# A gated two-layer block on one core: the order of attention's turn, PSUM operands in the routing, and second-layer weights loaded during attention

## The chip, the core and the metric

One core of a Trainium2 chip runs the whole program. The metric is the device time of one execution in microseconds (us), lower is better. The engines are named as in the profile: PE (TensorE matmuls; PEld its weight loads), DVE (VectorE), ACT (ScalarE), POOL (GpSimd) and SP (SyncE, which here only starts DMAs). A name with q behind it (PEq, SPq) is that engine's sequencer.

## What is computed

Eight sequences of 256 tokens, 256 features each, pass four gated additions. `ctx` has 77 rows in each sequence. All matrices are float32.

```
x = x + tanh(g_xattn[0]) * align(ctx_1024, layernorm(x))      # dynamic time warping, 8 batches
x = x + tanh(g_ffn[0])   * quantized_mlp(layernorm(x))        # 256 -> 1024 -> 256
x = x + tanh(g_xattn[1]) * attention(layernorm(x), ctx_1024)  # 12 heads of 64, 77 keys
x = x + tanh(g_ffn[1])   * experts(layernorm(x))              # 8 experts, the best 2 for each token

attention: q = layernorm(layernorm(x) @ Wq), k = layernorm(kv @ Wk), v = kv @ Wv
           softmax(q k / 8) v @ Wo + bo
experts:   gate = softmax(x @ Wg + bg); top 2; softmax of the two;
           sum over the two of p * (relu(x @ W1[e] + b1[e]) @ W2[e] + b2[e])
```

## The kernel before

The program runs in stages, each of them a block in which every engine has its own instruction list. The stages are `align`, `ffn`, `attention`, `route` and `experts`. The change touches the last three. The 2048 tokens are 16 tiles of 128.

**How a stage is ordered.** `pipeline(engine, stages, count, head)` (L821) writes out turns. In turn k the engine runs each entry (stage, lag) of its list, in the list's order, for tile k - lag. A lag is the number of turns that a tile's step comes after its first step, and an engine never runs out of order. So the position in the list decides what an engine does while it would otherwise wait. Turns 10 to 13 of DVE, ACT and POOL in attention are a hardware loop of two turns in the body; all others, and all of PE's, are written out. `wait(q["name"], n)` waits until the step `name` has been done n times; `.then_inc` counts it.

**Attention** (L1177 to L1562). PE's list is turn_p(0) (transposes of six heads' probabilities, L1434), query (x @ Wq, 4 matmuls of 384 columns, L1399), turn_p(1), scores (L1420), values(0) and values(1) (L1456), turn_x (L1366), turn_y (L1375), logits (the gate's scores, L1388), output (@ Wo, L1445) and turn_q (transposes of the query, L1409). Each f32 matmul appears twice in the trace. ACT copies results out of PSUM: copy_p(0) and copy_p(1) (L1337) behind turn_p(0) and turn_p(1), copy_o (L1344), copy_x (L1316), copy_y (L1350), exponent (L1330) and copy_q (L1324). turn_p(0) and turn_p(1) write the same two PSUM banks. DVE's list is stats (bn_stats and bn_aggr of x, L1477 and L1480), query_stats (L1491, L1494), norm (L1485), norm_y (L1549), query_norm (L1499), shift (maximum and subtraction, L1507 and L1510), divide (sum L1519, reciprocal L1522, multiplication L1524), add_out (L1530), keep_logits (L1558), add_x (L1534) and stats_y (L1540, L1543). POOL turns variances into reciprocal square roots (rstd, rstd_q, rstd_y) and copies the next keys. Of the waits these matter here:

```
turn_p(n), tile t:  wait(q["pn"], t + 1)                       # divide of this tile
query, tile t:      wait(q["qn"], t); wait(q["o1"], t - 4); wait(q["lg"], t - 6)
logits, output:     wait(q["qn"], ...) of the tile that query wrote last   # they share its bank
```

`o1` is counted by add_out, `lg` by keep_logits: query, output and logits share PSUM bank 2, so the query of a turn waits for the add_out and keep_logits of the turn before.

**Routing** (`route`, L1565 to L1809). A chain of small DVE operations computes for each token and choice a slot (L1773) and a lane (L1775). Then come three large ones: the one-hot table of slots (L1777, 32 x 39 elements in each partition), its products with four values for the first 16 columns (L1782, 2496 elements), and the one-hot of lanes (L1786, 4096 elements). POOL computes the products of the other 16 columns (L1641, 2496 elements). PE multiplies the 32 pairs (L1676), and DVE reads the sums (L1800 on), which give each slot its tokens. While this runs, SP loads W2 of all eight experts (8 DMAs of 1024 KB, L1620) into the region `late`, which attention used until then.

**Experts** (`experts`, L1812 to L1969). For each of 39 slots of 128 tokens, SP loads W1 of the slot's expert (1024 KB, L1851) into one of two buffers in the region `early`, POOL gathers the rows of y by an indirect DMA (L1873), PE transposes them (L1910), ACT copies them (L1894), PE runs layer1 (L1920) and layer2 (L1932), DVE adds biases and weighs, and POOL adds the rows to the output by an indirect DMA (L1882).

## Time and profile before

| what | us |
|---|---|
| three runs | 877.04, 879.69, 881.41 |
| median | 879.69 |
| the profiled execution | 880.77 |
| its span in the profile | 879.0 |
| attention in that span | 305 to 539 |
| routing | 539 to 571 |
| experts, with the copy to the output | 571 to 879 |

| engine | busy us | share of the span |
|---|---|---|
| PE | 668.2 | 76% |
| PEld | 536.6 | 61% |
| DVE | 535.4 | 61% |
| ACT | 321.7 | 37% |
| POOL | 311.8 | 35% |

The span is what the profile shows of the execution, 1.8 us less than its time. The shares are means over five stages with different limits, so each part of the change has to be read in its own stage.

### The profile page before, as it was taken

To read this page: it belongs to the slowest core of one execution; us is meant where nothing else is said; L and a number is where in the kernel's file an instruction comes from. 1 tells how busy PE (TensorE), PEld (TensorE's weight loads), DVE (VectorE), ACT (ScalarE), POOL (GpSimd) and SP (SyncE) were. 2 spreads that over 40 slices of the span, in tenths; PEclk is the share of its full clock that TensorE was granted. 3 is DMA by queue.
4 is the path that set the end of the run, shared out by engine and by line. 5 is a ranking of instruction groups with operands and counts; after the bars stand their busy time and mean duration, and the time that the engine had idled before them with its cause. 6 is when DMAs were issued, how large, how long until landed. Compare 5 with 4: busy or idle time off the path is not lost. (4 is left out here: it accounts for less than half of the span.)

```text
span 879.0 us, 14468 instructions
## 1 busy us (share of the span) xinstructions
PE 668.2 (76%) x4080; PEld 536.6 (61%) x4087; DVE 535.4 (61%) x1508; ACT 321.7 (37%) x609; POOL 311.8 (35%) x442
## 2 busy tenths in 40 slices
PE   4529963556565467899999874269999999999993
PEld 3414542223333245677778763169999999999992
DVE  4689988899997436688777744723333333333331
ACT  5675652578789424455455530000000000000000
POOL 5110000396788421221222110324444444444421
PEclk9958975556765569899999995579999999999997
DMA  6513213200000010000000004766666666666644
GB/s 216 141 21 48 42 24 115 53 1 1 0 1 1 1 50 1 7 25 25 19 26 25 25 31 157 250 215 169 186 180 183 183 177 183 180 178 180 180 121 112
DMA packets 64381, 81.99 MB, mean 93 GB/s; under 512 B 27993, under 2 KB 51497, under 8 KB 64137
## 3 DMA queue, kind: packets, MB, share of 16 engines
q1 hardware_dynamic: 54102, 64.85, 23.7%
q0 software_dynamic: 8448, 13.91, 8.3%
q10 hardware_dynamic: 1779, 2.60, 0.9%
q8 instruction: 25, 0.41, 0.2%
q14 instruction: 27, 0.22, 0.1%
HBM read 69.99 MB, written 13.46 MB: 95 GB/s over the span
## 5 line engine op out<-in xcount | busy, mean ns | idle before, releaser
L1920 PEld LDWEIGHTS banks<-arena,early 128*128 128x128 f32 x1248 | 146.8, 194 | 4.4 <-issue 2.5
L1920 PE MATMUL banks<-arena,early 128*128 128x128 f32 x1248 | 147.3, 277 | 1.9 <-DVE arena L1954 1.3
L1932 PE MATMUL banks<-late,arena 128*128 x624 | 141.2, 379 | 0.8 <-DVE arena L1962 0.8
L1932 PEld LDWEIGHTS banks<-late,arena 128*128 128x128 f32 x624 | 115.5, 190 | 15.3 <-issue 1.2
L1894 ACT ACTIVATE arena<-banks 128x256 f32<-128x256 f32 x39 | 14.9, 383 | 289.6 <-PE banks L1910 289.6
L1954 DVE TENSOR_TENSOR arena<-banks,arena 128x1024 f32<-128x1024 f32 x39 | 47.8, 1225 | 115.4 <-PE banks L1920 115.4
L1882 POOL DMA_INDIRECT sum_dram<-arena x39 | 62.0, 1591 | 27.9 <-POOL arena L1880 27.9
L1873 POOL DMA_INDIRECT arena<-y_dram,arena x39 | 51.1, 1309 | 27.7 <-POOL arena L1871 27.7
L1962 DVE TENSOR_TENSOR arena<-banks,keep 128x256 f32<-128x256 f32 x39 | 16.6, 425 | 68.2 <-PE banks L1932 68.2
L1399 PE MATMUL banks<-late,arena 128*128 128x384 f32 x128 | 52.1, 558 | 1.0 <-ACT arena L1316 1.0
L1445 PE MATMUL banks<-late,arena 128*128 128x256 f32 x192 | 47.8, 401 | 0.0
L1297 POOL TENSOR_SCALAR keep<-keep 128x1 f32<-128x1 f32 x16 | 3.5, 218 | 116.9 <-DVE keep L1543 98.2
L639 PE MATMUL banks<-late,arena 128*77 128x384 f32 x128 | 44.9, 506 | 0.0
L1880 POOL COPY arena<-arena 128x1 uint32 (+1 forms) x39 | 7.1, 182 | 98.5 <-DVE arena L1966 98.5
L1324 ACT ACTIVATE arena<-banks,late 128x128 f32<-128x128 f32 x96 | 35.1, 460 | 15.1 <-PE banks L1409 15.1
L1434 PE MATMUL banks<-keep,arena 128*77 128x128 f32 x192 | 27.9, 283 | 15.8 <-DVE arena L1524 11.2
L1445 PEld LDWEIGHTS banks<-late,arena 128*128 128x128 f32 x192 | 37.0, 199 | 4.8
L1010 PE MATMUL banks<-keep,late 77*128 77x256 f32 (+1 forms) x32 | 16.4, 608 | 30.1 <-DVE banks L1158 21.0
L1337 ACT ACTIVATE arena<-banks 77x768 f32<-77x768 f32 x32 | 25.8, 807 | 36.6 <-PE banks L1434 36.6
L941 POOL TENSOR_TENSOR arena<-arena 128x1024 f32<-128x1024 f32 x16 | 37.7, 2359 | 3.4 <-DVE arena L1136 3.3
L815 DVE SCALAR_TENSOR_TENSOR arena<-keep,arena,early 8x256 f32<-8x256 f32 x76 | 36.0, 473 | 4.3 <-DMA early<-jump_dram 1.7
L1491 DVE BATCH_NORM_STATS2 arena<-banks 128x6 f32<-128x384 f32 x32 | 16.5, 557 | 36.2 <-PE banks L1399 36.1
(293 smaller groups left out, 1382.5 us busy)
## 6 DMA issues: line engine op xcount, KB each, us to landing
early<-in_L_ffn_W_dram SPq DMA_DIRECT2D x39, 1024.0 KB, 6.7
late<-in_L_ffn_W_dram SPq DMA_DIRECT2D x8, 1024.0 KB, 11.9
sum_dram<-keep SPq DMA_DIRECT2D x17, 128.0 KB
keep<-in_x_dram SPq DMA_DIRECT2D x4, 512.0 KB, 10.0
arena<-in_L_ffn_w_dram POOLq DMA_DIRECT2D x2, 1024.0 KB, 7.2
y_dram<-keep SPq DMA_DIRECT2D x16, 128.0 KB
out_dram<-sum_dram SPq DMA_DIRECT2D x4, 512.0 KB, 5.5
keep<-in_L_ffn_b_dram SPq DMA_DIRECT2D x1, 1024.0 KB, 5.0
```

What stands on the lines that cost most here:

```text
L639: mm = pe.matmul(m.bank(bank + n)[0:S, 0, 0:INNER // 2], kvT[:, b, k, :], w[:, k, n * INNER // 2:(n + 1) * INNER // 2], start=(k == 0), st ...
L815: dve.scalar_tensor_tensor(hopjunk, m.iota[0:B, :], path[:, i + 1:i + 2], djump_b[:, i, :], ALU.is_le, ALU.mult, accum_out=path[:, i:i + 1 ...
L941: pool.tensor_tensor(w[p], w[p], g2, ALU.mult).then_inc(q["n2"], 1)
L1324: cp = act.activation(qT[p][:, i * P:(i + 1) * P], t_ps[:, i // 3, i % 3 * P:(i % 3 + 1) * P], ACT.Identity, bias=m.qb[:, i:i + 1], scale= ...
L1399: mm = pe.matmul(q_ps[:, n, :], hT[:, k * P:(k + 1) * P], wq[:, k, n * HALF:(n + 1) * HALF], start=(k == 0), stop=(k == KD - 1))
L1434: mm = pe.transpose(p_ps[0:S, i // 3, i % 3 * P:(i % 3 + 1) * P], prob[p][:, j * S:(j + 1) * S], m.ident)
L1445: mm = pe.matmul(m.bank(2)[:, 0, 0:D], oT[p][:, i * P:(i + 1) * P], wo[:, i, :], start=(i == 0), stop=(i == PAIRS - 1))
L1873: pool.indirect_dma_start(xs[p], None, m.y_dram, bass.IndirectOffsetOnAxis(ap=col[p], axis=0))\
L1882: pool.indirect_dma_start(m.sum_dram, bass.IndirectOffsetOnAxis(ap=dest[p], axis=0), result[p], None, compute_op=ALU.add).then_inc(added[p ...
L1920: mm = pe.matmul(h_ps[:, j, :], w1[p][:, k, j * P:(j + 1) * P], xT[:, k * P:(k + 1) * P], start=(k == 0), stop=(k == KD - 1))
L1932: mm = pe.matmul(m.bank(5)[:, 0, 0:D], hT[p][:, k * P:(k + 1) * P], w2[:, bass.ds(of[2], 1), k, :].rearrange("p e d -> p (e d)"), start=(k ...
L1954: dve.tensor_tensor(hT[p].rearrange("p (k j) -> p k j", k=HT), h_ps, b1.to_broadcast([P, HT, P]), ALU.add).then_inc(q["b"], 1)
```

## The change

1. In attention PE's list begins with query, and turn_p(1) comes after scores. DVE's divide is split into sum_up, invert and divide, with add_out and keep_logits between them. bn_aggr is split from bn_stats (gather, gather_y, query_gather), the statistics of x go to the end of the turn, and norm goes ahead of query_gather. POOL's rstd goes behind rstd_q and next_keys.
2. In the routing the slots, the lanes and the values of the first 16 columns are put into PSUM bank 0; the one-hot of lanes is written in two halves, with the products between them; PE's matmuls start after the first half.
3. W2 is loaded at the start of attention into `early`, W1 of the first slot at the start of the routing, and the W1 buffers are in `late`.

```diff
@@ attention, SP, after the gate's loads @@
+            for e in range(NE):
+                sp.dma_start(m.early.tensor[:, e * HT * D:(e + 1) * HT * D].rearrange("p (k d) -> p k d", k=HT),
+                             a["L1_ffn_W2"][e].rearrange("(k p) d -> p k d", p=P)).then_inc(m.ld_w2, 16)
...
-            pipeline(pool, [(rstd, 0), (rstd_q, 2), (next_keys, 3), (rstd_y, 6)], TILES, HEAD)
+            pipeline(pool, [(rstd_q, 2), (next_keys, 3), (rstd, 0), (rstd_y, 6)], TILES, HEAD)
...
-            pipeline(pe, [(turn_p(0), 5), (query, 2), (turn_p(1), 5), (scores, 3), (values(0), 5), (values(1), 5),
+            pipeline(pe, [(query, 2), (turn_p(0), 5), (scores, 3), (turn_p(1), 5), (values(0), 5), (values(1), 5),
...
-            pipeline(dve, [(stats, 0), (query_stats, 2), (norm, 1), (norm_y, 7), (query_norm, 2), (shift, 3), (divide, 4),
-                           (add_out, 6), (keep_logits, 8), (add_x, 6), (stats_y, 6)], TILES, HEAD)
+            pipeline(dve, [(query_stats, 2), (norm, 1), (query_gather, 2), (norm_y, 7), (query_norm, 2), (shift, 3),
+                           (sum_up, 4), (add_out, 6), (invert, 4), (keep_logits, 8), (divide, 4), (add_x, 6),
+                           (stats, 0), (stats_y, 6), (gather, 0), (gather_y, 6)], TILES, HEAD)
...
+    slot_ps, lane_ps = (m.bank(0)[:, 0, n * COPIES:(n + 1) * COPIES] for n in range(2))
+    row_ps = m.bank(0)[:, 0, 128:128 + TILES * (PARTS - 1)].rearrange("p (n v) -> p n v", v=PARTS - 1)
...
@@ route, SP @@
-            for e in range(NE):
-                sp.dma_start(m.late.tensor[:, e * HT * D:(e + 1) * HT * D].rearrange("p (k d) -> p k d", k=HT),
-                             a["L1_ffn_W2"][e].rearrange("(k p) d -> p k d", p=P)).then_inc(m.ld_w2[e], 16)
+            sp.dma_start(m.w1[0], a["L1_ffn_W1"][0].rearrange("(k p) h -> p k h", p=P)).then_inc(m.ld_w1[0], 16)
...
@@ route, PE @@
                 if n == TILES:
                     pe.wait_ge(q["half"], 1)
+                    pe.wait_ge(q["onehot"], 4)
...
@@ route, DVE @@
+            dve.wait_ge(q["split"], 6)
+            dve.tensor_copy(row_ps, row[:, 0:TILES]).then_inc(q["split"], 1)
...
+            def on_lane(n):
+                copies = slice(n * TILES, (n + 1) * TILES)
+                dve.tensor_tensor(onlane[:, copies], m.iota[:, 0:P].unsqueeze(1).to_broadcast([P, TILES, P]),
+                                  lane_ps[:, copies].unsqueeze(2).to_broadcast([P, TILES, P]),
+                                  ALU.is_equal).then_inc(q["onehot"], 1)
+            on_lane(0)
...
-                              row[:, 0:TILES].unsqueeze(3).to_broadcast([P, TILES, PARTS - 1, SLOTS]), ALU.mult)\
+                              row_ps.unsqueeze(3).to_broadcast([P, TILES, PARTS - 1, SLOTS]), ALU.mult)\
                .then_inc(q["onehot"], 1)
-            dve.tensor_tensor(onlane, m.iota[:, 0:P].unsqueeze(1).to_broadcast([P, COPIES, P]),
-                              lane.rearrange("p c t -> p (c t)").unsqueeze(2).to_broadcast([P, COPIES, P]),
-                              ALU.is_equal).then_inc(q["onehot"], 1)
+            on_lane(1)
...
@@ experts, PE, layer2 @@
-                if isinstance(s, int) and s < NE:
-                    wait(m.ld_w2[s], 16)
+                if isinstance(s, int) and s == 0:
+                    wait(m.ld_w2, 16 * NE)
```

PE in attention, from the output of one full turn to the values of the next, before (a row is an instruction with its line, its operands' regions and its shape):

```order
L1445 MATMUL banks<-late,arena 128x256 x6
L1409 MATMUL banks<-keep,arena 128x128 x6
L1434 MATMUL banks<-keep,arena 77x128 x6
L1399 MATMUL banks<-late,arena 128x384 x4
L1434 MATMUL banks<-keep,arena 77x128 x6
L1420 MATMUL banks<-arena 128x154 x6
L1456 MATMUL banks<-arena,late 64x128 x12
```

and changed:

```order
L1449 MATMUL banks<-late,arena 128x256 x6
L1413 MATMUL banks<-keep,arena 128x128 x6
L1403 MATMUL banks<-late,arena 128x384 x4
L1438 MATMUL banks<-keep,arena 77x128 x6
L1424 MATMUL banks<-arena 128x154 x6
L1438 MATMUL banks<-keep,arena 77x128 x6
L1460 MATMUL banks<-arena,late 64x128 x12
```

The query (384 columns) now follows the transposes of the query before it directly, and both sets of probability transposes come after it, with the scores between them.

DVE in attention, from the subtraction of a full turn to the next turn's query statistics, before (924 columns are the 12 x 77 scores, 128x8 the gate's logits):

```order
L1510 TENSOR_TENSOR arena<-banks,arena 128x924
L1519 TENSOR_REDUCE arena<-arena 128x12
L1522 RECIPROCAL arena<-arena 128x12
L1524 TENSOR_TENSOR arena<-arena 128x924
L1530 TENSOR_TENSOR keep<-banks,late 128x256
L1558 TENSOR_TENSOR keep<-banks,keep 128x8
L1534 SCALAR_TENSOR_TENSOR keep<-keep 128x256
L1540 BN_STATS keep<-keep 128x6
L1543 BN_AGGR keep<-keep 128x2
L1477 BN_STATS arena<-keep 128x6
L1480 BN_AGGR arena<-arena 128x2
L1491 BN_STATS arena<-banks 128x6 x2
```

and changed:

```order
L1518 TENSOR_TENSOR arena<-banks,arena 128x924
L1527 TENSOR_REDUCE arena<-arena 128x12
L1543 TENSOR_TENSOR keep<-banks,late 128x256
L1532 RECIPROCAL arena<-arena 128x12
L1573 TENSOR_TENSOR keep<-banks,keep 128x8
L1537 TENSOR_TENSOR arena<-arena 128x924
L1547 SCALAR_TENSOR_TENSOR keep<-keep 128x256
L1481 BN_STATS arena<-keep 128x6
L1553 BN_STATS keep<-keep 128x6
L1486 BN_AGGR arena<-arena 128x2
L1558 BN_AGGR keep<-keep 128x2
L1497 BN_STATS arena<-banks 128x6 x2
```

add_out (128x256 from banks) and keep_logits (128x8) now stand ahead of the multiplication of 924 columns.

DVE in the routing, the large operations, before and changed:

```order
L1777 TENSOR_TENSOR arena<-keep,arena 128x32x39
L1782 TENSOR_TENSOR arena<-arena 128x16x156
L1786 TENSOR_TENSOR arena<-keep,arena 128x4096
L1790 TENSOR_TENSOR arena<-keep,arena 128x273
```

```order
L1799 TENSOR_TENSOR arena<-keep,banks 128x32x39
L1805 TENSOR_TENSOR arena<-keep,banks 128x2048
L1812 TENSOR_TENSOR arena<-arena,banks 128x16x156
L1805 TENSOR_TENSOR arena<-keep,banks 128x2048
L1818 TENSOR_TENSOR arena<-keep,arena 128x273
```

Each of the large operations now has one operand in PSUM (banks), and the products come between the two halves of the one-hot of lanes.

## Rows read from the trace of the kernel before

**Rows 1.** The page, TensorE's granted clock in 40 slices of 22 us

```profile
PEclk9958975556765569899999995579999999999997
```

**Rows 2.** Timeline of a written-out turn: start, duration, engine, line, [idle before]

```profile
391.98 2.75 PE L1399 MATMUL banks<-late,arena 128*128 128x384 f32 x8
...
394.56 0.82 PE L1434 MATMUL banks<-keep,arena 128*77 128x128 f32 x6
394.76 1.03 DVE L1491 BATCH_NORM_STATS2 arena<-banks 128x6 f32<-128x384 f32 x2 [1.49 <-PE banks L1399]
395.22 1.74 PE L1420 MATMUL banks<-arena 128*128 128x154 f32 x12
395.42 0.81 ACT L1337 ACTIVATE arena<-banks 77x768 f32<-77x768 f32 x1 [1.39 <-PE banks L1434]
...
396.89 1.53 PE L1456 MATMUL banks<-arena,late 77*64 77x128 f32 x24
...
399.21 2.84 PE L1445 MATMUL banks<-late,arena 128*128 128x256 f32 x12
399.24 1.12 DVE L1510 TENSOR_TENSOR arena<-banks,arena 128x924 f32<-128x924 f32 x1
...
401.42 0.23 DVE L1522 RECIPROCAL arena<-arena 128x12 f32<-128x12 f32 x1
401.68 1.12 DVE L1524 TENSOR_TENSOR arena<-arena 128x924 f32<-128x924 f32 x1
...
402.72 0.42 DVE L1530 TENSOR_TENSOR keep<-banks,late 128x256 f32<-128x256 f32 x1
...
402.85 0.88 PE L1434 MATMUL banks<-keep,arena 128*77 128x128 f32 x6
403.05 0.16 DVE L1558 TENSOR_TENSOR keep<-banks,keep 128x8 f32<-128x8 f32 x1
```

**Rows 3.** Timeline, the next turn's first PE work (DVE in its loop)

```profile
415.08 0.88 PE L1434 MATMUL banks<-keep,arena 128*77 128x128 f32 x6 [0.75 <-DVE arena L1524]
```

**Rows 4.** Timeline, the first turn with probabilities (turn 5), PE

```profile
340.75 0.88 PE L1434 MATMUL banks<-keep,arena 128*77 128x128 f32 x6 [3.93 <-DVE arena L1524]
341.47 4.44 PE L1399 MATMUL banks<-late,arena 128*128 128x384 f32 x8
```

**Rows 5.** Groups by line, DVE: norm

```profile
L1485 DVE TENSOR_SCALAR arena<-keep,arena 128x256 f32<-128x256 f32 (+1 forms) x16 | 6.1, 383 | 1.0 <-POOL arena L1280 1.0
```

**Rows 6.** Timeline, the end of attention, PE: turn_p(0) of turn 20, output of turn 21

```profile
515.74 0.82 PE L1434 MATMUL banks<-keep,arena 128*77 128x128 f32 x6
...
527.89 5.46 PE L1445 MATMUL banks<-late,arena 128*128 128x256 f32 x12
```

**Rows 7.** Timeline of the routing's large operations

```profile
552.84 2.76 DVE L1782 TENSOR_TENSOR arena<-arena 128x2496 f16<-128x2496 f16 x1
552.89 6.95 POOL L1641 TENSOR_TENSOR arena<-arena 128x2496 f16<-128x2496 f16 x1 [12.25 <-DVE arena L1777]
555.52 8.61 DVE L1786 TENSOR_TENSOR arena<-keep,arena 128x4096 f16<-128x4096 f32 x1
...
564.18 4.41 PE L1676 MATMUL banks<-arena 128*128 128x195 f16 x32 [16.74 <-DVE arena L1786]
...
568.63 0.20 DVE L1800 CAST arena<-banks 128x39 uint32<-128x39 f32 x1 [3.46 <-PE banks L1676]
```

**Rows 8.** Busy time by stretch, the last three columns are PEclk, DMA share, GB/s

```profile
556.00:560.00 4.00, 0.00 (x0) 0.00 (x0) 4.00 (x1) 0.00 (x0) 3.85 (x1) 0.50 1.10 348
```

**Rows 9.** Timeline, the start of the experts

```profile
571.05 1.15 POOL L1873 DMA_INDIRECT arena<-y_dram,arena  x1 [0.63 <-POOL arena L1871]
...
576.52 0.69 PE L1910 MATMUL banks<-keep,arena 128*128 128x128 f32 x2 [7.93 <-DMA arena<-y_dram,arena]
...
577.77 5.34 PE L1920 MATMUL banks<-arena,early 128*128 128x128 f32 x32 [0.56 <-ACT arena L1894]
```

**Rows 10.** One line, POOL's indirect DMA to the output: issue to landing

```profile
DMA to landing us min/median/max: 3.7/3.9/4.6
```

More of the change, by code:

```diff
@@ L1477, in stats, with gather @@
                 dve.bn_stats(st[p], work(t)).then_inc(q["st"], 1)
+            def gather(t, p):
                 wait(q["st"], t + 1, alone=True)
@@ L1512, in shift, with sum_up @@
                                   .to_broadcast([P, 2, 6, S]), ALU.subtract).then_inc(q["sub"], 1)
-            def divide(t, p):
+            def sum_up(t, p):
                 rows = prob[p].rearrange("p (h s) -> p h s", s=S)
@@ L1519, in divide, with invert @@
                 dve.tensor_reduce(total, rows, AX.X, ALU.add).then_inc(q["total"], 1)
+            def invert(t, p):
                 wait(q["total"], t + 1)
@@ L1522, in divide @@
                 dve.reciprocal(rden, total).then_inc(q["rden"], 1)
+            def divide(t, p):
+                rows = prob[p].rearrange("p (h s) -> p h s", s=S)
                 wait(q["rden"], t + 1)
@@ L1572, in route @@
     arena = m.arena
+    m.w1 = [m.late.take(P, KD * HID, at=p * KD * HID).rearrange("p (k h) -> p k h", k=KD) for p in range(2)]
     m.token = arena.take(P, SLOTS + 1, U32, at=0)
@@ L1591, in route @@
     tokens = arena.take(P, TILES)
-    where, slot, lane = (arena.take(P, COPIES).rearrange("p (c t) -> p c t", c=2) for _ in range(3))
+    where, slot = (arena.take(P, COPIES).rearrange("p (c t) -> p c t", c=2) for _ in range(2))
+    slot_ps, lane_ps = (m.bank(0)[:, 0, n * COPIES:(n + 1) * COPIES] for n in range(2))
     onlane = arena.take(P, COPIES * P, F16).rearrange("p (n j) -> p n j", n=COPIES)
@@ L1823, in experts @@
     xT, hT = arena.take(P, D), pair(HT * P)
-    w1 = [m.early.take(P, KD * HID, at=p * KD * HID).rearrange("p (k h) -> p k h", k=KD) for p in range(2)]
-    w2 = m.late.tensor[:, :].rearrange("p (e k d) -> p e k d", e=NE, k=HT)
+    w1 = m.w1
+    w2 = m.early.tensor[:, :].rearrange("p (e k d) -> p e k d", e=NE, k=HT)
     q = {n: sem(n) for n in "col dest xT xTc H b hT Y biased res".split()}
     ld = [sem(f"ld_rows{p}") for p in range(2)]
-    ld_w1 = [sem(f"ld_w1_{p}") for p in range(2)]
+    ld_w1 = m.ld_w1
     added = [sem(f"added{p}") for p in range(2)]
@@ L1925, in layer2 @@
             def layer2(s, p):
[L1927 to L1928 removed]
+                if isinstance(s, int) and s == 0:
+                    wait(m.ld_w2, 16 * NE)
                 wait(q["hT"], s + 1)
@@ L1978, in build @@
         m.ld_attn = ctx.enter_context(nc.semaphore("ld_attn"))
-        m.ld_w2 = [ctx.enter_context(nc.semaphore(f"ld_w2_{e}")) for e in range(NE)]
+        m.ld_w1 = [ctx.enter_context(nc.semaphore(f"ld_w1_{p}")) for p in range(2)]
+        m.ld_w2 = ctx.enter_context(nc.semaphore("ld_w2"))
         before = nc.snapshot_sems()
```

13 lines of the change are left out of this document (9 added, 4 removed).

## The prediction

> **What bounds the kernel now.** I read the page first, for how busy PE is and at what clock, and then the timeline of each stage that the change touches. The granted clock falls in the slices between 308 and 330 us, and again between 527 and 593 us, around the routing; between 374 and 527 us it is 0.9 or more [rows 1]. The experts stage is not changed inside, and after its first slot PE works there without a pause, so it keeps its length.
>
> In attention one turn is a loop through two engines. PE starts the query at 391.98; DVE takes its statistics at 394.76 after 1.49 us of idling, and its work up to the end of the multiplication by the reciprocal, at 402.80, fills 8.04 us. The transposes of the probabilities wait for exactly that (402.85), and the next query stands behind them, 0.72 us later [rows 2, 4]. So the period is 402.85 + 0.72 - 391.98 = 11.59 us although neither engine is full. Where DVE runs its hardware loop the turn takes 415.08 - 402.85 = 12.23 us and PE idles 0.75 us for the same multiplication [rows 2, 3]. At the start it is worse: in turn 5 PE idles 3.93 us for it, and then runs the query in 4.44 us in place of 2.75, at a lower clock [rows 2, 4].
>
> In the routing three large operations run one after another, although they are on two engines. DVE's products take 2.76 us from 552.84. POOL's start at 552.89, yet end only at 559.84. DVE's one-hot of 4096 columns takes 8.61 us from 555.52; at the rate of the products (2.76 us for 2496 elements, 1.1 ns each) it would take 4.5 [rows 7]. The missing 4.1 us is the time until POOL ended (559.84 - 555.52 = 4.32). I read it as one engine holding something that the other needs, in turns: DVE, POOL (4.3 us), DVE. PE starts only behind all of it, at 564.18, and needs 4.41 us; DVE goes on at 568.63.
>
> **The change, part by part.** The sum is made against the profiled execution (880.77 us), and is moved to the median, 1.08 us lower, at the end.
>
> *Routing.* All large DVE operations get one operand from PSUM. Before, the products began at 552.84, right behind the table. Now a copy of the 16 x 4 values is added (0.2 to 0.25, as the small reciprocal [rows 2]), so the first half of the one-hot starts at about 553.05 and takes half of 8.61 - 4.32, thus 2.15: 555.2. The products take 2.76: 558.0. The second half ends at 560.2. PE starts at 558.05 with 16 of its 32 matmuls, half of 4.41 is 2.2, thus until 560.3, and the other 16 until 562.5, since POOL, unhindered from 553.1, needs 4.3 and is done by 557.5. DVE reads the sums at 562.6 in place of 568.63: **6.0 us saved**. The small operations of DVE that then stand behind the second half are done before PE is. All rests on DVE and POOL no longer excluding each other. The Trainium skill (SBUF — State Buffer, Who interferes with whom) says that a VectorE instruction with two SBUF inputs shares a read interface with GpSimd, and one with at most one does not; by it the 6.0 stands in full, and without it only the overlap of PE is left (the first rival). A price against the change: the subtraction with an operand in banks takes 1.12 us for 924 columns, the multiplication with both in SBUF 1.12 as well [rows 2], so PSUM operands cost nothing here. The Trainium skill (VectorE: DVE Perf Modes, the TRN2 errata) puts a PSUM source at 120 cycles against 58 for each instruction; by it five operations would give back 0.3 us, but the rows show none of it.
>
> *Attention, full turns.* The query no longer waits for the multiplication, but a new loop closes. The query needs add_out and keep_logits of the turn before, which wait for the output. From the output's start: 2.84 until its end, 0.04 to DVE, add_out 0.33, invert 0.26, keep_logits 0.16, about 0.1 back to PE: 3.73. From the query's start to the output's: 399.21 - 391.98 = 7.23, and 0.66 for turn_p(0), which now stands in between (394.56 to 395.22): 7.89. Further, values(1) needs ACT's copy of turn_p(1)'s result, which had the scores in front of it before. It is there 0.82 + 0.04 + 0.81 + about 0.15 = 1.82 after turn_p(1) starts, and PE arrives after 0.66 + 0.73 = 1.39, so it waits 0.43 [all rows 2]. The period is 3.73 + 7.89 + 0.43 = **12.05 us**. DVE's own work in a turn is about 10.5 (11.59 less the 1.49 idle, and the short waits between bn_stats and bn_aggr gone), so it idles some 1.4 at add_out, in front of which it has nothing else. Thus a full turn is longer than the 11.59 before, and only the four loop turns gain a little.
>
> *Attention, start.* In turns 2 to 4 query_stats to query_norm is the path, and norm (0.38 [rows 5]) now stands in it: +0.4 each, thus about +1.0 (some of it falls in a wait for ACT). In turn 5 the query starts right behind turn_q, at 336.8 + 1.2 = 338.0, not at 341.47, and full clock is likely since the 3.93 of idle is gone: 2.75. The first divide ends at 341.6 (340.7 before, +0.9). PE then needs 6.9 until the next query: turn_p(0), scores, turn_p(1), values, turn_x and turn_q by their spacings 5.5, the copy of 0.43, and 0.95 for ACT's copy ahead of turn_q. So turn 6 starts its query at 348.55, turn 7 (no turn_y, no logits yet) 11.2 later, turn 8 11.4, turn 9 12.05: 383.2, where it was 391.98 [rows 2]. **8.8 us ahead.**
>
> *Attention, end.* Eight more full turns bring turn 17's query to 383.2 + 8 x 12.05 = 479.6. Without queries turn_p(0) is the first of a turn again, and now add_out and keep_logits stand ahead of its multiplication: output's end, 0.04, 0.33, 0.26, 0.2, 1.12, 0.05, thus 2.0 us of idle in each of turns 19 and 20, and 1.3 in turn 18. Turn 17's output starts at 487.6 and ends at 490.5; the turns' first transposes then start at 492.5, 503.2 and 513.1 (each 5.1 from the transposes to the output at the least, 5.9 with scores). Turn 20's was 515.74 before [rows 6]. From there nothing differs. **Attention gains 2.6 us**, between a head of 8.8 and what full turns and end give back.
>
> *Weights.* 8 MB at 348 GB/s [rows 8] are 24 us of saturated DMA, moved from the routing to attention's first turns. No step waits there for a DMA; SP's own stores come from turn 6 on, 50 us later, and in the routing small DVE and PE work ran beside the same load. I take 0; the bounds are 0 and 1.5 (the first gather below, slowed by loads). The first gather takes 576.52 - 571.05 = 5.47 us beside two W1 loads, and indirect DMAs to the output land in 3.9 [rows 9, 10]. Now one W1 load runs beside it. Bounds 0 and 1.6; I take **1.0**. W1 of slot 0 itself was not waited for: PE began 0.1 to 0.2 after ACT's copy. The cost of waiting for all of W2 at slot 0 is nothing, since it landed 200 us before.
>
> Sum: 6.0 + 2.6 + 1.0 = 9.6, thus 871.2 on the profiled execution and **870.1 us** beside the median of 879.69. About 0.5% (4.4 us) is what a measurement of this kernel can tell from no change, so faster means below 875.3.
>
> **Rivals.**
> (a) *The one-hot is slow by itself*, 8.61 / 4096 = 2.1 ns an element, whatever POOL does. For it: no row shows the operation alone. Against it: the surplus equals POOL's rest to 0.2 us. The halves would take 4.3 each, the second ends at 564.5, PE at 566.7: 2.0 saved in place of 6.0, **874.1 us**. Chance 0.10.
> (b) *The clock falls at attention's end or start.* The idle of 2.0 in two turns running, each with a second pause of 1, may be enough for a lower clock; an output at it takes 5.46 in place of 2.84 [rows 2, 6]. One such output takes away the 2.6, a slow query in turn 6 (+1.7) more: **873 to 875.5 us**. Chance 0.20.
> (c) *The full turn is shorter than 12.05*, if PE or DVE hands over faster or the copy wait hides: at 11.6 nine turns give 4.0 more, **866 us**. Chance 0.15.
> (d) *Slower: the new waits bring the clock down in full turns.* PE would pause twice in each, 0.43 and about 0.35. Against it: with 0.75 in one piece the clock stays up [rows 1, 3]. At the low clock query and output alone take 4.44 - 2.75 + 5.46 - 2.84 = 4.3 us more in a turn [rows 2, 4, 6]. Two such turns cancel most of the 9.6, three make it 883.0, and from four on, **887 us**, it is measurably slower. Chance 0.04.
> My forecast has the remaining 0.51.
>
> **Numbers.** Below 865 lies part of (c) with the gather's best bound; above 875.5 the tail of (b), (a) with a lost 2.6, and (d). The range is 865.0 to 875.5. Faster: 0.51 + 0.15 + most of (b) 0.17 + (a) 0.07 = 0.90; slower 0.04; same 0.06.
>
> **What would show it.** In the changed profile: DVE's halves of 2048 columns about 2.2 us each while POOL's products, beside them, take 4.3; DVE reading the sums some 6 us nearer to the routing's start; in attention the query right behind turn_q in turn 5; query to query 12.0 to 12.1 in full turns, with PE idle ahead of the query for keep_logits and ahead of values(1) for ACT, and DVE idle ahead of add_out; turn_p(0) behind idle of 2 us in turns 19 and 20. It is wrong if the halves take 4.3, if the period is 11.6 or 13, or if attention is not 1 to 4 us shorter.

## The result, and the profile after

The changed kernel takes 874.92 us (median of 5 executions, 873.58 to 877.46), the kernel before 880.98 beside it: ratio 0.9947 with a 95% interval of 0.9927 to 0.9968, so 4.7 us faster (2.9 to 6.4). The two medians by themselves lie 6.1 us apart, inside that interval. Repeated later on another occasion the ratio was 0.9943 (0.9920 to 0.9966). The forecast was 870.1, 9.6 us faster. The time lies in the range and on the forecast side, but about half of the gain is missing.

The profiled execution took 877.46 us (span 875.7, against 879.0 before). It is the slowest of the five; a faster one of the same program is read below. The page's granted clock in 40 slices, to be held against [rows 1]:

```profile
PEclk9958975566667569999999956589999999999997
```

A slice is 21.9 us. The run of nines now ends with the 23rd slice, at 503 us, where it ended with the 24th, at 527: the low clock at attention's end comes one slice, or two turns, earlier.

The timeline of a full turn, PE and DVE, from query to query (start, duration, engine, line; in brackets the idle time before and what ended it), against [rows 2]:

```profile
381.46 2.82 PE L1403 MATMUL banks<-late,arena 128*128 128x384 f32 x8
...
384.11 0.82 PE L1438 MATMUL banks<-keep,arena 128*77 128x128 f32 x6
...
387.10 1.84 PE L1460 MATMUL banks<-arena,late 77*64 77x128 f32 x24
...
389.73 2.84 PE L1449 MATMUL banks<-late,arena 128*128 128x256 f32 x12
...
392.60 0.42 DVE L1543 TENSOR_TENSOR keep<-banks,late 128x256 f32<-128x256 f32 x1 [1.51 <-PE banks L1449]
392.94 0.22 DVE L1532 RECIPROCAL arena<-arena 128x12 f32<-128x12 f32 x1
393.08 0.10 DVE L1573 TENSOR_TENSOR keep<-banks,keep 128x8 f32<-128x8 f32 x1
393.20 1.12 DVE L1537 TENSOR_TENSOR arena<-arena 128x924 f32<-128x924 f32 x1
...
393.33 1.53 PE L1403 MATMUL banks<-late,arena 128*128 128x384 f32 x4
```

The loop is the one that was forecast: DVE idles 1.51 for the output, then add_out, the reciprocal and keep_logits, and 0.15 behind keep_logits' end the next query starts. The turn takes 393.33 - 381.46 = 11.87 us. Eight of them lead to turn 17's query at 476.43.

The end of attention, PE alone:

```profile
499.75 0.88 PE L1438 MATMUL banks<-keep,arena 128*77 128x128 f32 x6 [1.81 <-DVE arena L1537]
501.62 1.11 PE L1438 MATMUL banks<-keep,arena 128*77 128x128 f32 x6 [0.99 <-ACT arena L1341]
502.66 2.83 PE L1460 MATMUL banks<-arena,late 77*64 77x128 f32 x24
...
506.62 5.47 PE L1449 MATMUL banks<-late,arena 128*128 128x256 f32 x12
513.89 0.88 PE L1438 MATMUL banks<-keep,arena 128*77 128x128 f32 x6 [1.81 <-DVE arena L1537]
515.76 1.53 PE L1438 MATMUL banks<-keep,arena 128*77 128x128 f32 x6 [0.99 <-ACT arena L1341]
...
521.18 5.20 PE L1449 MATMUL banks<-late,arena 128*128 128x256 f32 x12
529.50 0.69 PE L1379 MATMUL banks<-keep 128*128 128x128 f32 x2 [3.12 <-DVE keep L1564]
...
542.24 0.34 PE L1676 MATMUL banks<-keep 64*128 64x64 f32 x1 [0.53 <-PEq L1237]
```

These are turns 19, 20 and 21 and the start of the routing. In turns 19 and 20 turn_p(0) waits 1.81 us for the multiplication by the reciprocal, and turn_p(1) 0.99 for ACT. And behind each such pair the work is slow: values 2.83 in place of 1.84, the output 5.47 and 5.20 in place of 2.84. The clock fell twice. The granted clock was 0.50 from 502.2 to 512.0, was 1.00 again by 512.5 (turn 20's first transposes take 0.88), and was 0.51 from 515.6 to 525.5. Before, it fell only ahead of turn 21's output [rows 6], although turn 18 had a pause of 1.80 us, 0.37 us of idle ahead of the transposes in front of it:

```profile
500.77 0.85 PE L1434 MATMUL banks<-keep,arena 128*77 128x128 f32 x6 [1.80 <-ACT arena L1337]
```

The routing of the changed kernel starts at 542.24, where it was 539.59.

The routing's large operations, against [rows 7]:

```profile
554.24 1.45 DVE L1799 TENSOR_TENSOR arena<-keep,banks 128x1248 f16<-128x1248 f32 x1
555.61 2.28 DVE L1805 TENSOR_TENSOR arena<-keep,banks 128x2048 f16<-128x2048 f32 x1
555.84 4.39 POOL L1658 TENSOR_TENSOR arena<-arena 128x2496 f16<-128x2496 f16 x1 [12.54 <-DVE arena L1799]
557.80 2.75 DVE L1812 TENSOR_TENSOR arena<-arena,banks 128x2496 f16<-128x2496 f16 x1
560.47 2.28 DVE L1805 TENSOR_TENSOR arena<-keep,banks 128x2048 f16<-128x2048 f32 x1
560.61 4.29 PE L1694 MATMUL banks<-arena 128*128 128x195 f16 x32 [10.51 <-DVE arena L1812]
...
564.93 0.20 DVE L1828 CAST arena<-banks 128x39 uint32<-128x39 f32 x1 [1.14 <-PE banks L1694]
567.36 1.15 POOL L1903 DMA_INDIRECT arena<-y_dram,arena  x1 [0.63 <-POOL arena L1901]
...
573.11 0.69 PE L1940 MATMUL banks<-keep,arena 128*128 128x128 f32 x2 [8.21 <-DMA arena<-y_dram,arena]
...
574.36 0.55 PE L1950 MATMUL banks<-arena,late 128*128 128x128 f32 x1 [0.56 <-ACT arena L1924]
```

POOL's products take 4.39 us in place of 6.95, the one-hot of lanes 2.28 + 2.28 in place of 8.61, and DVE's and POOL's work overlap. From the routing's first transposes to DVE's reading of the sums it is 564.93 - 542.24 = 22.69 us, where it was 568.63 - 539.59 = 29.04. The gather takes 573.11 - 567.36 = 5.75, against 5.47 [rows 9]. The sum of the stages is +2.65 - 6.35 + 0.28, and -0.19 for a first layer1 of 5.15 in place of 5.34: -3.6 us, where the spans differ by 3.3.

So the routing gave what was forecast, and the rest of the forecast (2.6 in attention, 1.0 at the gather) did not come. What remains to be explained is attention's end and, smaller, the gather.

### The profile page after: what moved, and what is told of

Its sections match the earlier page's. It is cut to its first block and busy times, and to the rows that moved or that the text cites. A ratio compares the mean times of both kernels' runs of the same rounds, so it can differ in the third digit from the quotient of the medians.

```text
span 875.7 us, 14471 instructions
## 1 busy us (share of the span) xinstructions
PE 674.6 (77%) x4086; PEld 539.9 (62%) x4087; DVE 526.7 (60%) x1510; ACT 322.2 (37%) x609; POOL 307.6 (35%) x442
## 5 line engine op out<-in xcount | busy, mean ns | idle before, releaser
L1950 PEld LDWEIGHTS banks<-arena,late 128*128 128x128 f32 x1248 | 146.7, 193 | 4.4 <-issue 2.5
L1950 PE MATMUL banks<-arena,late 128*128 128x128 f32 x1248 | 147.1, 277 | 1.9 <-DVE arena L1984 1.3
L1962 PE MATMUL banks<-early,arena 128*128 x624 | 141.2, 379 | 0.8 <-DVE arena L1992 0.8
L1962 PEld LDWEIGHTS banks<-early,arena 128*128 128x128 f32 x624 | 115.5, 190 | 15.3 <-issue 1.2
L1903 POOL DMA_INDIRECT arena<-y_dram,arena x39 | 49.3, 1265 | 27.7 <-POOL arena L1901 27.7
L1449 PE MATMUL banks<-late,arena 128*128 128x256 f32 x192 | 52.8, 432 | 0.0
L1403 PE MATMUL banks<-late,arena 128*128 128x384 f32 x128 | 48.9, 529 | 2.2 <-ACT arena L1320 1.2
L1449 PEld LDWEIGHTS banks<-late,arena 128*128 128x128 f32 x192 | 40.4, 218 | 6.0
L1010 PE MATMUL banks<-keep,late 77*128 77x256 f32 (+1 forms) x32 | 16.4, 609 | 30.8 <-DVE banks L1158 21.7
L941 POOL TENSOR_TENSOR arena<-arena 128x1024 f32<-128x1024 f32 x16 | 37.8, 2360 | 3.8 <-DVE arena L1136 3.7
L946 POOL TENSOR_TENSOR arena<-arena 128x1024 f32<-128x1024 f32 x16 | 37.7, 2356 | 0.1
L1281 POOL TENSOR_SCALAR arena<-arena 128x1 f32<-128x1 f32 x16 | 3.1, 191 | 97.4 <-DVE arena L1486 70.9
L1403 PEld LDWEIGHTS banks<-late,arena 128*128 128x128 f32 x128 | 25.1, 206 | 19.7 <-issue 6.7
## 6 DMA issues: line engine op xcount, KB each, us to landing
keep<-in_x_dram SPq DMA_DIRECT2D x4, 512.0 KB, 10.0
out_dram<-sum_dram SPq DMA_DIRECT2D x4, 512.0 KB, 5.9
```

What stands on the lines that cost most here:

```text
L941: pool.tensor_tensor(w[p], w[p], g2, ALU.mult).then_inc(q["n2"], 1)
L946: pool.tensor_tensor(w[p], w[p], c2, ALU.add).then_inc(q["h2"], 1)
L1403: mm = pe.matmul(q_ps[:, n, :], hT[:, k * P:(k + 1) * P], wq[:, k, n * HALF:(n + 1) * HALF], start=(k == 0), stop=(k == KD - 1))
L1449: mm = pe.matmul(m.bank(2)[:, 0, 0:D], oT[p][:, i * P:(i + 1) * P], wo[:, i, :], start=(i == 0), stop=(i == PAIRS - 1))
L1903: pool.indirect_dma_start(xs[p], None, m.y_dram, bass.IndirectOffsetOnAxis(ap=col[p], axis=0))\
L1950: mm = pe.matmul(h_ps[:, j, :], w1[p][:, k, j * P:(j + 1) * P], xT[:, k * P:(k + 1) * P], start=(k == 0), stop=(k == KD - 1))
```

## The experiments

Theory: the idle of 1.8 us ahead of turn_p(0) in turns 19 and 20, which DVE's new order makes, lets the clock fall two turns earlier; without it attention would end well ahead of the kernel before. Rival: something else brings the clock down there (the power or the total work so far), or the idle alone costs the time.

**DVE's order in the last turns.** From turn 17 on DVE divides ahead of add_out:

```diff
-def pipeline(eng, stages, count, head):
+def pipeline(eng, stages, count, head, last=None, since=99):
-        for stage, lag in stages:
+        for stage, lag in (last if k >= since else stages):
...
-                           (stats, 0), (stats_y, 6), (gather, 0), (gather_y, 6)], TILES, HEAD)
+                           (stats, 0), (stats_y, 6), (gather, 0), (gather_y, 6)], TILES, HEAD,
+                     [(query_stats, 2), (norm, 1), (query_gather, 2), (norm_y, 7), (query_norm, 2), (shift, 3),
+                      (sum_up, 4), (invert, 4), (divide, 4), (add_out, 6), (keep_logits, 8), (add_x, 6),
+                      (stats, 0), (stats_y, 6), (gather, 0), (gather_y, 6)], 17)
```

> The changed kernel, with one edit: from turn 17 of attention on (where no query is left that the order would serve) DVE does sum_up, invert, divide and only then add_out and keep_logits. Theory (the idle ahead of turn_p(0) in turns 19 and 20 is what the order costs at the end, and it lets TensorE's clock fall): turn 19 starts its transposes 1.9 us earlier than in the changed kernel (at 497.8), turn 20 7.7 later (505.5, not 513.9), the outputs of turns 19 and 20 take 2.84 us, not 5.47 and 5.20, and attention ends 12 to 13 us earlier, so the time is 862 to 864 us on the scale where the changed kernel has 875. Rival (the clock falls at this point whatever DVE's order is, as it did one turn later before): only the 1.8 us of idle in each of two turns go, 3 to 4 us in all, and the outputs still take over 5 us.

Measured: 866.35 us against 880.35 before, ratio 0.9837 (0.9819 to 0.9855). The timeline of its end, PE:

```profile
498.73 0.82 PE L1438 MATMUL banks<-keep,arena 128*77 128x128 f32 x6
...
503.74 2.84 PE L1449 MATMUL banks<-late,arena 128*128 128x256 f32 x12
506.41 0.82 PE L1438 MATMUL banks<-keep,arena 128*77 128x128 f32 x6
...
511.41 2.84 PE L1449 MATMUL banks<-late,arena 128*128 128x256 f32 x12
...
518.56 5.30 PE L1449 MATMUL banks<-late,arena 128*128 128x256 f32 x12
...
530.18 0.34 PE L1679 MATMUL banks<-keep 64*128 64x64 f32 x1 [0.53 <-PEq L1237]
```

The idle of 1.81 is gone, outputs take 2.84 until turn 21, and the routing starts at 530.18, 12.1 us earlier than in the changed kernel. The time is some 2 us above the 862 to 864 expected: the first PE work after attention is slower here (the 32 matmuls of the routing 5.41 in place of 4.29, the first layer1 5.99 in place of 5.15).

**Filling the idle.** This tells the clock from the idle itself: DVE's order stays as changed, and PE gets 14 more matmuls ahead of turn_p(0) in turns 19 and 20.

```diff
+            def fill(t, p):
+                if t >= 14:
+                    wait(q["sub"], TILES)
+                    for _ in range(14):
+                        pe.matmul(m.bank(0)[:, 0, 0:P], m.ident, m.ident, start=True, stop=True)
-            pipeline(pe, [(query, 2), (turn_p(0), 5), (scores, 3), (turn_p(1), 5), (values(0), 5), (values(1), 5),
+            pipeline(pe, [(query, 2), (fill, 5), (turn_p(0), 5), (scores, 3), (turn_p(1), 5), (values(0), 5), (values(1), 5),
```

> The changed kernel, with DVE's order as it is, and 14 extra 128x128 f32 matmuls of the identity into the unused bank 0 ahead of turn_p(0) in each of turns 19 and 20 (their results are never read). They add no work to the path, they fill PE's idle of 1.8 us. Theory (the clock falls because PE idles): the waits stay, but the outputs of turns 19 and 20 take 2.84 us; turn 20 starts at 509.5 in place of 513.9, and attention ends about 8.9 us earlier: 866 us where the changed kernel has 875. Rival (the clock falls for another reason, or the fill is too little): outputs over 5 us, time 875 or more.

Measured: 871.47 us, ratio 0.9902 (0.9873 to 0.9931).

```profile
498.00 3.29 PE L1470 MATMUL banks<-keep 128*128 128x128 f32 x28
501.12 0.82 PE L1438 MATMUL banks<-keep,arena 128*77 128x128 f32 x6
...
506.13 2.84 PE L1449 MATMUL banks<-late,arena 128*128 128x256 f32 x12
508.80 3.29 PE L1470 MATMUL banks<-keep 128*128 128x128 f32 x28
511.93 0.82 PE L1438 MATMUL banks<-keep,arena 128*77 128x128 f32 x6
...
516.93 2.84 PE L1449 MATMUL banks<-late,arena 128*128 128x256 f32 x12
```

The extra matmuls took 3.29 us, more than the idle of 1.8, and so delayed each of the two turns. Nevertheless both outputs take 2.84, and the routing starts at 535.44, 6.8 us ahead of the changed kernel. Useless work in the pause saves time, so most of the cost is the clock's, not the pause's. And with more work the clock stays up, so neither the power nor the total work so far brings it down here.

The size was missed by 5 us: I had expected 866 us, and fillers that add nothing to the path. From the output's end to turn_p(0) it is now 2.95 us in place of 1.80, so the two turns start 1.15 us later each. By the ratios (0.9902 against 0.9947) the fillers save 4.0 us of the changed kernel's time; with the 2.3 us that they add themselves, the clock costs some 6.3 us at the median. That is a rough estimate: each ratio is known to 0.2 or 0.3%, and the PE work behind attention varies too.

**The changed kernel once more**, on the same occasion as the three kernels under Combinations and the last one under The gather.

> The changed kernel itself, beside the others on one chip, so that they are compared with it and not only with the kernel before. Expected as measured: ratio 0.9947, 875.5 us. By the theory that the low clock at attention's end has no fixed length it may be up to 4 us off from one execution to the next: outputs at 5.2 to 5.5 in two turns (19, 20), or in one only as in the run with the old routing.

Measured: 873.60 us (ten executions, 872.09 to 880.03), ratio 0.9943 (0.9920 to 0.9966). The one profiled took 872.09, the least of the ten, 5.4 us less than the profile above, of the same program. Busy time by stretch, of the first profile and of this one (length, then PE, PEld, DVE, ACT, POOL busy; the last three columns are the granted clock, DMA share and GB/s):

```profile
499.70:512.10 12.40, 11.34 (x54) 8.89 (x54) 2.44 (x5) 2.70 (x4) 0.79 (x2) 0.60 0.07 22
513.80:526.40 12.60, 11.50 (x54) 9.31 (x54) 1.46 (x5) 2.70 (x4) 0.78 (x2) 0.59 0.06 21
```

```profile
498.90:509.70 10.80, 9.80 (x54) 8.01 (x54) 2.39 (x5) 2.70 (x4) 0.78 (x2) 0.68 0.08 26
511.50:519.50 8.00, 6.82 (x54) 5.39 (x54) 1.43 (x5) 2.70 (x4) 0.78 (x2) 1.00 0.10 34
```

The rows are turns 19 and 20, from turn_p(0) to the output's end, the same 54 matmuls each time. At the full granted clock they take 7.9 us, at 0.6 (mostly at the lower level, 1.2 GHz) 12.4 to 12.5. So the low clock cost 4.4 + 4.6 = 9.0 us in the first profile, and 10.8 - 7.9 = 2.9 in this one. Here it came back within turn 19's output, which took 4.01 us (the granted clock is 1.00 from 508.5 on), and behind turn 20's pauses, again 1.81 and 0.99, it did not fall. The other profiles with add_out ahead of the division show the same two cases: one fall, 2.9 us, in the kernel with the old routing and in the one with DVE's and POOL's lists alone; two falls, 9 us, in the one that holds W1 back. Which case the executions without a profile were is not shown.

The stages of this execution against those before: attention +4.3 us (0.8 of it from an earlier start), the routing 23.81 in place of 29.04, the gather 5.44 in place of 5.47, the first layer1 6.07 in place of 5.34. That makes 8.8 us, where the spans differ by 8.7. So here attention gave more than forecast, and what was missing was lost at the routing's matmuls (5.41 us), at layer1 and at the gather. The Trainium skill (TensorE: Matmul & The Clock Gate, What's actually happening) says of a kernel's start that the number of matmuls at the low clock varies from run to run; here the time at the low clock varies from run to run in the middle of a kernel too (9.0 and 2.9 us lost).

**The parts of the change, one by one.** The routing alone, on the kernel before (W2 is still loaded in the routing):

> The kernel before with the routing alone rewritten (operands in PSUM, one-hot in two halves, PE after the first half); W2 is still loaded in the routing, attention is the old one. Theory (DVE and POOL excluded each other): routing start to DVE's read of the sums 22.7 us, not 29.0, the products on POOL 4.4 us beside DVE's first half of 2.3 us; the time 6.3 us below the kernel before. If the load of W2 beside it slowed these operations, the gain would be smaller, and the halves longer than 2.3 us. The gather at the start of the experts again takes 5.5 us or a little more, since W1's two loads stand beside it.

Measured: 875.45 us against 880.35, ratio 0.9939 (0.9919 to 0.9959), 4.9 us where 6.3 were expected. The halves take 2.28 and POOL's products 4.39 even beside W2's load:

```profile
553.39 4.39 POOL L1643 TENSOR_TENSOR arena<-arena 128x2496 f16<-128x2496 f16 x1 [12.54 <-DVE arena L1784]
```

POOL's own operands are the same as before. The 6.95 - 4.39 = 2.56 us that it no longer needs are about the 2.71 for which DVE's products, with both operands in SBUF, ran beside it [rows 7]. The routing lasts 23.8 us instead of 29.04, because the 32 matmuls took 5.41 in place of 4.41, and the first layer1 took 6.17 in place of 5.34. Thus 29.04 - 23.8 + 1.0 = 6.2 us were gained ahead of the matmuls, and 1.0 + 0.8 in the profiled execution went back to PE at a lower clock.

The changed kernel with the old routing:

> The changed kernel with the old routing (operands in SBUF, one one-hot of 4096 columns), attention and weight loads as changed. Theory: the three large operations again run one after another, DVE's read of the sums is 29.0 us behind the routing's start, and the time is 6.3 us above the changed kernel's and 2 to 3 us above that of the kernel before. Rival (part of the changed kernel's 6.3 us comes from W2's load having left the routing): less than 5 us above the changed kernel.

Measured: 878.66 us, ratio 0.9977 (0.9968 to 0.9987). In its profile the clock was low in turn 19 only (output 4.17, turn 20's 2.84), and the routing starts at 537.71. All of the change but the routing is worth 1.7 us (880.35 - 878.66), with what attention's end loses. I had expected 6.3 us above the changed kernel. By the ratios it is 2.6 to 3.0, below the 5 that my rival named (part of the gain comes from W2's load having left the routing). That rival falls all the same: the old routing takes 24.60 us up to its 32 matmuls here without the load (537.71 to 562.31) and 24.59 with it. A part of what makes the difference small is the PE work behind: the 32 matmuls and the first layer1 take 4.29 + 5.24 here and 5.41 + 6.07 in the second profile of the changed kernel.

W2's and W1's loads alone, in the kernel before:

> The kernel before with the weights alone moved: W2 loaded at the start of attention, W1 of slot 0 at the start of the routing, lists and routing as before. Theory (no transfer was waited for, so nothing is gained or lost): within 1.5 us of the kernel before; attention's first turns, 305 to 330, and the routing's 29.0 us unchanged; gather to transposes 5.5 to 5.7 us. Rival (8 MB in attention's first turns delay its first steps, or its code): attention's query of turn 2 or 3 more than 0.5 us later against its start.

Measured: 880.85 us against 879.98, ratio 1.0001 (0.9989 to 1.0013). Nothing is gained or lost beyond 1.2 us. The first transposes of the experts come 5.30 us behind the gather, beside one load of W1 in place of two (5.47 before).

PE's list alone, in the kernel before:

```diff
-            pipeline(pe, [(turn_p(0), 5), (query, 2), (turn_p(1), 5), (scores, 3), (values(0), 5), (values(1), 5),
+            pipeline(pe, [(query, 2), (turn_p(0), 5), (scores, 3), (turn_p(1), 5), (values(0), 5), (values(1), 5),
```

> The kernel before with PE's list in attention alone changed (query first, turn_p(1) behind the scores). Theory (the gain in attention comes from PE's list; add_out ahead of the multiplication is what closes the slower loop and costs the end): the query of turn 9 starts near 381.5 as in the changed kernel, full turns take about 11.75 us because DVE does the multiplication while it would wait for the output, the last turns have no idle of 1.8 us and the clock stays up until the output of turn 20, attention ends at about 528 in place of 539.6 (before) and 542.2 (changed), and the time is 11 us below the kernel before. Rival (the two lists need each other, since query must wait for add_out behind the multiplication): full turns of 12 us or more and attention no shorter than 536.

Measured: 870.65 us against 879.98, ratio 0.9888 (0.9866 to 0.9909). One line of the diff gives 9.3 us between the medians (11 expected), where the whole change gives 6.0 counted in the same way. Turn 9's query starts at 381.29, and full turns take 11.82; in DVE's loop the query waits 0.36 for keep_logits, and they take 12.1. In the last turns PE does not idle ahead of turn_p(0), since DVE divides before add_out as it always did, and turn 20's output takes 2.84. The routing starts at 527.90:

```profile
527.90 0.34 PE L1659 MATMUL banks<-keep 64*128 64x64 f32 x1 [0.89 <-PEq L1237]
```

DVE's and POOL's lists alone:

> The kernel before with DVE's and POOL's lists in attention alone changed. PE's transposes again stand ahead of the query, and wait for a multiplication that now waits for the output. Theory: the loop is output 2.84, add_out, invert and keep_logits 0.84, multiplication 1.12, turn_p(0) and query to output 7.9, 12.8 us a full turn; with about nine full turns and two to three last ones that idle 1.8 us, 10 to 14 us slower than the kernel before, about 892. Rival (interleaving the statistics gives DVE more than the order costs): not slower than before.

Measured: 896.34 us, ratio 1.0195 (1.0135 to 1.0255), 16.4 us slower, more than the 10 to 14 expected. PE and DVE in its full turn:

```profile
400.69 2.84 PE L1445 MATMUL banks<-late,arena 128*128 128x256 f32 x12
...
403.56 0.42 DVE L1539 TENSOR_TENSOR keep<-banks,late 128x256 f32<-128x256 f32 x1 [0.54 <-PE banks L1445]
403.90 0.22 DVE L1528 RECIPROCAL arena<-arena 128x12 f32<-128x12 f32 x1
404.04 0.10 DVE L1569 TENSOR_TENSOR keep<-banks,keep 128x8 f32<-128x8 f32 x1
404.15 1.12 DVE L1533 TENSOR_TENSOR arena<-arena 128x924 f32<-128x924 f32 x1
...
405.33 0.88 PE L1434 MATMUL banks<-keep,arena 128*77 128x128 f32 x6 [1.15 <-DVE arena L1533]
406.05 1.13 PE L1399 MATMUL banks<-late,arena 128*128 128x384 f32 x3
```

With turn_p(0) still first on PE, the output's end, add_out, the reciprocal, keep_logits and the multiplication stand one behind the other in every turn: PE idles 1.15 us in each, and the turn takes 12.59. That is what the end of the changed kernel does, where there is no query left to put in front.

**Combinations.** The change without DVE's and POOL's new lists in attention:

> The change without the new lists of DVE and POOL in attention: PE's list, the new routing and the weights' loads stay. If the effects add up, it is 9.3 us (PE's list alone) + 4.9 (the routing alone) + 0.1 (the weights) below the kernel before: ratio 0.984, 866 us, and better than the changed kernel by 9. Rival: the gain of the routing needs a clock that is up, and comes out as 6.35 in the trace here: 864.5. Other rival: the interleaved statistics are needed beside the new routing (there is no path for it that I see), and it stays at 870. In the trace: full turns 11.8, turn 20's output 2.84, routing starts at 527 to 529, and takes 22.7 to 23.8.

Measured: 863.57 us against 879.58, ratio 0.9813 (0.9796 to 0.9829), 16.0 us less than before, and 10.0 less than the changed kernel on the same chip (873.60). The routing starts at 527.80 and takes 22.8 us. The sum of the parts is 9.3 + 4.9 = 14.2 (the weights give nothing; the expectation counted 0.1 for them). The 1.8 us more are within the intervals of the three ratios, so they are not shown to be real. In the profiles its 32 matmuls took 4.42 and its first layer1 5.40, where they took 5.41 and 6.17 with the routing alone.

The change with the division ahead of add_out in all turns, and the statistics interleaved:

```diff
-                           (sum_up, 4), (add_out, 6), (invert, 4), (keep_logits, 8), (divide, 4), (add_x, 6),
+                           (sum_up, 4), (invert, 4), (divide, 4), (add_out, 6), (keep_logits, 8), (add_x, 6),
```

> The change with DVE's list of attention altered in one point: sum_up, invert and divide stand together ahead of add_out and keep_logits in all turns; the statistics stay interleaved. It tells apart which part of DVE's list costs. If add_out ahead of the division alone is at fault (idle of 1.8 us in turns 19 and 20, low clock), the clock stays up as with PE's list alone, and the interleaved statistics save DVE about 0.3 in the turns of its hardware loop (12.1 to 11.8): routing starts at 525 to 528, time 863 to 866, at or below the run without DVE's new lists. Rival: the interleaved statistics cost too (norm behind query_stats, gather late: the kernel with DVE's lists alone was 16 us slower): full turns of 12.2 or more, the time 868 or more.

Measured: 866.37 us, ratio 0.9847 (0.9831 to 0.9864), as much as with the last turns' order alone (866.35). Its loop turns take 11.95 to 12.29, 12.1 on average as with DVE's old list, so the interleaved statistics do not bring the 0.3 that I expected of them; in the changed kernel, which differs in that order alone, these turns take 11.87. Of the 10.0 us that separate the changed kernel from the one with DVE's old list, add_out ahead of the division thus costs 7.2 (873.60 - 866.37), and the interleaved statistics with POOL's list the other 2.8. The routing starts at 528.61, and its 32 matmuls take 5.41. In the profiles those 2.8 are 2.4, 0.8 of it in attention and 1.6 in the two slower pieces of PE work behind it (5.41 + 6.05 against 4.42 + 5.40). The granted clock rose at about 549.3 us in the faster kernel, within its 32 matmuls, and at about 552.7 in the slower one, behind them. Why is open.

**The gather.** In the changed kernel SP's load of W1 for slot 1 waits for slot 0's transposes, so that nothing runs beside the first gather:

```diff
+                if isinstance(s, int) and s == 1:
+                    wait(q["xT"], 1)
                 wait(q["H"], s - 1, alone=True)
```

> The changed kernel, with SP's load of W1 for slot 1 held until the first gather has landed and been transposed, so that no other transfer runs beside the gather. Theory (the gather takes its own time, and the loads beside it cost nothing): 5.3 to 5.8 us from its issue to PE's transposes as before, and no change in the time. Rival (my estimate of 1.0 us for less traffic was right in kind, one load is as bad as two): 4 us or less.

One execution, 875.3 us, too few to compare its time. Its timeline:

```profile
566.14 1.15 POOL L1905 DMA_INDIRECT arena<-y_dram,arena  x1 [0.63 <-POOL arena L1903]
...
569.09 0.69 PE L1942 MATMUL banks<-keep,arena 128*128 128x128 f32 x2 [5.41 <-DMA arena<-y_dram,arena]
...
570.34 6.49 PE L1952 MATMUL banks<-arena,late 128*128 128x128 f32 x32 [0.57 <-ACT arena L1926]
```

The gather takes 2.95 us in place of 5.75. Over all the profiles it took 5.30 to 5.75 us beside one load and 5.47 to 5.59 beside two, so one W1 load beside it costs 2.3 to 2.8 us, as much as two; the changed kernel moves 351 GB/s in the middle of it (569 to 572 us). I had expected the gather's own time to be the larger part; that fell. But layer1 then takes 6.49 in place of 5.15, and 1.3 of the 2.8 are lost again. The clock is at 0.50 at its start in both; here it stays there until about 576.0, 5.6 us into layer1, in the changed kernel until about 577.2, 2.8 us into it. The Trainium skill (DMA: Bandwidth & Descriptors, Queues, rings and completion order) says that each DMA engine goes round its queues by whole packets; with that a gather waits behind the packets of one load as behind those of two, and the trace agrees (5.75 and 5.47).

The same wait on top of the best kernel:

> The kernel without DVE's and POOL's new lists in attention, and in the experts SP's load of W1 for slot 1 waits for slot 0's transposes. Theory: the gather beside no load takes 3.0 in place of 5.75 us, of which a layer 1 at a lower clock gives back about 1.3, so 1.0 to 1.5 us below the run without the wait, about 864.7. Rival: the clock gives back all of it, or W1 of slot 1 comes late: within 0.3 us of it.

Measured: 861.29 us, ratio 0.9787 (0.9770 to 0.9803), 2.3 us below the kernel without the wait, more than the 1.0 to 1.5 expected. The gather takes 3.0 us there (553.72 to 556.73) and the first layer1 5.38, no slower than the 5.40 of the other, so the loss of 1.3 did not come back; its 32 matmuls took 5.33, against 4.42. This kernel, PE's list, the new routing, the new loads, DVE's old list and the one wait, beats the kernel before by 18.3 us and the changed one by 12.3.

## Why the prediction was half right

- *Routing, 6.0.* Measured 6.35 in the first profile, as written up to the matmuls: halves of 2.28 (2.15 forecast), products 2.75, POOL 4.39 (4.3), all side by side. In the second profile it was 5.2, as the matmuls took 5.41 in place of the 4.41 that the sum had. The reading that DVE and POOL excluded each other holds, and rival (a) falls. It is what the Trainium skill (SBUF — State Buffer, Who interferes with whom) says of two SBUF inputs against one, and 6.95 against 4.39 us is its price here. PE starts behind the products, 18.4 us after the routing's start (18.5 forecast), and its last 16 matmuls wait for nothing.
- *PSUM operands at no cost.* The products took 2.75 with an operand in PSUM and 2.76 without: right.
- *Attention's start, 8.8 ahead.* 10.5 (381.46 against 391.98). Turn 5's query came at 337.01 (338.0 forecast) and took 2.85 us: the idle and the low clock there are gone, as forecast.
- *Full turn, 12.05.* 11.87. The loop through add_out and keep_logits is there, with DVE idle for 1.51 ahead of add_out (1.4 forecast). The 0.43 ahead of values(1) does not show as idle; the values took 1.84 in place of 1.53. From the output's start to the query it took 3.60 (3.73 forecast), from the query to the output 8.27 (8.32). Over eight turns that is 1.4 us, a part of rival (c)'s direction, though not its 11.6.
- *Attention's end: the step that failed.* The sentence "From there nothing differs. Attention gains 2.6 us" took the two idles of 2.0 us in turns 19 and 20 (measured 1.81, and 1.15 in turn 18 for the 1.3) at the price of the idle alone. They brought the clock down: rival (b), with a chance of 0.20, is what happened. And its price was too small. It counted one output, 2.6 us, but all of PE's work of a turn can be slower, 4.4 to 4.6 us in a turn, and two turns can be hit: 9.0 us in one profile and 2.9 in the other. Without it turn 21's first work would have started at 529.50 - 9.0 = 520.5, 6.2 us ahead of the 526.7 before; with it, it came 2.8 behind. The first two experiments show the cause from both sides: no idle, or an idle filled with useless work, and the clock stays. That the time fell within rival (b)'s 873 to 875.5 is in part luck: its price for the clock was too small, and the head and the full turns brought 3.1 us more than the sum gave them (1.7 + 1.4). That is also why attention still gained 4.3 us in the second profile, where the clock fell once; the rest of the miss lies in the gather and in the PE work behind attention (below).
- *The gather, 1.0: missed too.* -0.3 in the first profile and 0.0 in the second. I had laid the part of its 5.47 us above an undisturbed landing on two W1 loads. One load is as bad as two; the bound of 1.6 was too small as well for what an empty queue gives, as the gather alone takes 3.0.
- *Weights, 0.* Right, measured alone (1.0001).
- *What the sum left out.* The first PE work behind the routing's long pauses has no fixed price: over these profiles the 32 matmuls took from 4.29 to 5.41 us and the first layer1 from 5.15 to 6.49. It is not a matter of coming earlier alone: with the routing alone both came at the same time as before and took 11.6 us together, where they took 9.75; of the eight kernels that came earlier five were slower too, by 1.0 to 1.7 us, and three were not. It took back up to 1.8 us of the gain, and no run shows what decides it.

The deeper fault was to judge the change as one. PE's list alone is worth 9.3 us. With it in place, DVE's and POOL's lists bring 0.2 us in each of the four loop turns (11.87 against 12.1), and cost 10.0 in all (873.60 against 863.57).

## What to carry to other kernels

An order that is best for a full pipeline must be read again for the turns in which it drains: a step that hid a wait (here the query) is missing there, and the list that was right for steady turns made an idle of 1.8 us where none had been. A pause of PE is to be priced not by its length alone but also by the work behind it, should the clock fall: here 2.9 to 4.6 us a turn for a pause of 1.8 with one of 1.0 behind it, while a pause of 1.80 in turn 18 of the kernel before cost no more than itself. A filler or another order for the last turns is a cheap trial. When one change moves several lists, make each alone: one line gave more than the whole.

## What was not expected of the hardware

- Behind the same two pairs of pauses the clock fell twice in one execution and once, for less than a turn, in another. Attention ended 7.0 us apart (542.24 and 535.29), and the program's time was 5.4 us apart (877.46 and 872.09).
- A gather of 128 rows took 3.0 us alone, 5.30 to 5.75 beside one load of 1 MB and 5.47 to 5.59 beside two.
- At almost the same instant (546.16 and 546.97 us) the same 32 matmuls took 4.42 us in one kernel and 5.41 in another whose PE work until then was the same but for 0.8 us.
